# Early loads for the experts and paired score steps at the start of attention

## The chip, the cores and the metric

The kernel runs on one core of a Trainium2 chip. The metric is the device time of one execution in microseconds, the median of several runs; lower is better. The program computes in float32, and its matmuls take operands of type fp32r: a value is split into a high part, cast to fp32r, and a low part, the rest, and a product is the sum of three terms (high by high, high by low, low by high).

## The reference, cut to what matters

The whole is four residual layers on x of shape (2, 8, 256, 512): batches B, channels C, rows H, columns W. The first two matter here:

```python
# layer 0: attention of 8 heads per (batch, channel), 32 rows of a head, 512 positions
q = _rope(split_heads(_conv(_mcl(x, Wq, bq), q_conv_w, q_conv_b, 3)))
k = _rope(split_heads(_conv(_mcl(x, Wk, bk), k_conv_w, k_conv_b, 3)))
v = split_heads(_conv(_mcl(x, Wv, bv), v_conv_w, v_conv_b, 3))
qk = jnp.einsum('bceqd,bcekd->bceqk', q, k) / math.sqrt(h)
a = jax.nn.softmax(qk, axis=-1)
o = jnp.einsum('bceqk,bcekd->bceqd', a, v)
return _conv(_mcl(o, Wo, bo), o_conv_w, o_conv_b, 0)      # the "mixing"
# layer 1: one expert per channel, tokens are the rows, 512 -> 2048 -> 512
h = jax.nn.relu(jnp.einsum('etm,ehm->eth', xe, fc1_weight) + fc1_bias)
o = jnp.einsum('eth,ehm->etm', h, fc2_weight) + fc2_bias
...
x = x + _L0_conv_ref(_gn(x), ...)
x = x + _L1_conv_ref(_gn(x), ...)
x = x + _L2_conv_ref(_gn(x), ...)      # two sphere convolutions
x = x + _L3_conv_ref(_gn(x), ...)
```

`_gn` is a group norm, so each layer needs the statistics of all that the layer before wrote.

## The kernel before, in words

The program (`program`) runs stages one after the other. Each is a block of five instruction streams (SP for loads, TensorE, VectorE, ScalarE, GpSimd) that wait for each other by semaphores; all engines leave a block together. A `Scope` holds the tiles and semaphores of a stage, and on leaving it a small block lets GpSimd clear the semaphores.

The stages are: `front` (q, k, v projections to memory); for each batch `conv_qkv` and `attention`; `project_mix` (output projection and mixing of channels, adds x, writes x1); `group_stats`; `experts`; two sphere convolutions. Tiles that several of the first stages use are in `Shared`: `pt` (8192 columns), `qk` (high and low, four slots), `ts`, `tq`.

**Attention** works in 16 groups g (half a channel each: four heads), eight steps n per group, two heads j per step. The scores of a step (`scores`, L818) run 11 steps (`LEAD`) ahead of its key products: VectorE finds their row maximum (`maximum`, L968), entry by entry, e = 2(n+11)+j. Scores go to three banks `ps_a` (`RING`), e % 3; a step waits until the banks it needs were reduced. From step 0 on, each step also does `keys` (L828, into three banks `ps_c`, whose maximum is subtracted by a further matmul, L835), which ScalarE turns into exponentials (L908); three steps later `values` (L858) and `sums` (L866). At steps -4 and -2 the values and the split maxima of group 0 are transposed on TensorE into banks of `ps_c` (`turn_values` L841, `turn_maxima` L849), and ScalarE copies them out. VectorE splits the maxima of a group by a cast and a subtraction (L975, L977). GpSimd rotates q and k of the groups by five operations each (`rotate`, L782 to L791); group 0 is rotated mostly by `conv_qkv` (there GpSimd, ScalarE L633, GpSimd L627).

**The mixing** has 16 iterations n (`NN`; eight quarters-of-rows q for each batch): TensorE projects (L1067) one iteration ahead and mixes (L1080); ScalarE evacuates to the high and the whole value (L1104) and issues the stores of the iteration two before (L1095); GpSimd makes the low part (L1120); VectorE adds the rows of x (`r`, loaded by SP two iterations ahead, L1056) and takes statistics (L1136, L1140). Results `y` have two buffers.

**The experts** begin with loads on SP: the biases `b1T`, the tokens `xa` of expert 0 (two loads), then weights `f1` and `f2` in parts of 1 MB (four parts of 512 rows per expert, two buffers each). TensorE transposes the tokens (L1243), ScalarE normalises them (L1300) after it has cast the first weights to their high part (L1306):

```python
high_first(0, 0)
act.wait_ge(prep, 2)
for r in range(WT):
    normalise(0, r, 0)
```

VectorE makes the low parts (L1348, L1353), then TensorE does `first` (L1253) and `second` (L1264).

Of the kernel before, what the change touches and what calls it, by code (L numbers as in the profile page):

```python
# [12 lines left out]
P = 128  # L13
# [18 lines left out]
TW = 96  # L32
# [523 lines left out]
class Shared:  # L556
# [123 lines left out]
def attention(nc, ctx, b, Q, rope, ad, eye, ahead_of_mix, shared):  # L680
# [43 lines left out]

    turn = {}
# [14 lines left out]
    with nc.Block() as block:  # L740
# [36 lines left out]
        @block.gpsimd  # L777
        def _(pool):
            def rotate(g):
                src = Q[:, 0:2, g % FH * C + g // FH, 0:W]  # L780
                cos, sin = (rope[:, k:k + 1, :].broadcast_to([P, 2, W]) for k in range(2))
                nc.gpsimd.tensor_tensor(tq[:, :], src, cos, ALU.mult).then_inc(rot, 1)  # L782
                pool.wait_ge(swap_in[g % 2], (g // 2 + 1) * 32)
                nc.gpsimd.tensor_tensor(ts[:, g % 2], ts[:, g % 2], sin, ALU.mult).then_inc(rot, 1)
                if g >= KEPT:
                    pool.wait_ge(filled, last_keys(g - KEPT))
                pool.wait_ge(rot, 4 * g - 2)
                nc.gpsimd.tensor_tensor(qk[0][:, g % KEPT], tq[:, :], ts[:, g % 2], ALU.add).then_inc(rot, 1)
# [12 lines left out]
            nc.gpsimd.memset(ones[:, :], 1.0).then_inc(set_up, 1)  # L801
            nc.gpsimd.memset(nmx[:, :, :, :, :].bitcast(F32), 0.0).then_inc(set_up, 1)
            pool.wait_ge(roped_first, 1)
            for g in range(1, KEPT):
                rotate(g)
            for g in range(NG):
                divide(g)
                if g + KEPT < NG:
                    rotate(g + KEPT)

        @block.tensor
        def _(pe):
            def scores(n, j, k):
# [4 lines left out]
                ins = nc.tensor.matmul(ps_a[:, e % RING], qk[a][rows, g % KEPT, 0, t * P:(t + 1) * P], qk[v][rows, g % KEPT, 1],  # L818
# [25 lines left out]
            def turn_maxima(g):  # L844
                e = turn["maxima", g]
                pe.wait_ge(split, g + 1)
                pe.wait_ge(emptied, e - RING + 1) if e >= RING else None
# [23 lines left out]
            for n in range(-LEAD, STEPS + AV_LAG):  # L871
                ahead = n + LEAD < STEPS
                if ahead:
                    if (n + LEAD) % PER_G == 0:
                        g = (n + LEAD) // PER_G
                        pe.wait_ge(roped if g else roped_first, g or 1)
                    if scored_at(n, 1) >= RING:
                        pe.wait_ge(maxed, scored_at(n, 1) - RING + 1)
                if 0 <= n < STEPS:
                    pe.wait_ge(emptied, max(turn["keys", n, 1] - RING + 1, turn["maxima", n // PER_G] + 1))  # L880
                for k in range(3):
                    for j in range(2):
                        if ahead:
                            scores(n, j, k)
# [14 lines left out]
        def _(act):  # L899
# [35 lines left out]

            for n in range(-LEAD, STEPS + AV_LAG + 1):
# [13 lines left out]
        def _(dve):  # L950
# [13 lines left out]
            def maximum(n, j):  # L964
# [3 lines left out]
                nc.vector.tensor_reduce(nm[:, g % 2, t, h:h + 1], ps_a[:, e % RING], AX_X, ALU.max, negate=True).then_inc(maxed, 1)  # L968
# [57 lines left out]
def project_mix(nc, ctx, x, Q, tiles, x1, t_out, shared):  # L1026
# [5 lines left out]
    g = Scope(nc, ctx, "pm")  # L1032
    NN = B * NQ
    wt, bias, cb, own, r = tiles.wt, tiles.bias, tiles.cb, tiles.own, tiles.r
    wkp = [g.sb(f"wk_{k}", [P, 2, 2, RQ * CQ], F32R) for k in ("high", "low")]
    mf, y = (shared.pt[:, k * 4 * W:(k + 1) * 4 * W].rearrange("p (n k w) -> p n k w", n=2, k=2) for k in range(2))
    mp = [g.sb(f"m_{k}", [P, 2, 2, W], F32R) for k in ("high", "low")]
# [12 lines left out]
    with nc.Block() as block:  # L1050
        @block.sync
        def _(sp):
            for n in range(2, NN):
                sp.wait_ge(summed, 2 * (n - 1))
                for half in range(2):
                    sp.dma_start(r[:, n % 2, half], mix_rows(x, n, half)).then_inc(r_in[n % 2], 16)  # L1056

# [65 lines left out]
        def _(dve):  # L1123
            flat = [a.rearrange("p k o f -> p (k o f)") for a in (wkp[0][:, :, :, :], wkp[1][:, :, :, :])]
# [29 lines left out]
def experts(nc, ctx, x1, fc1, b1, fc2, b2, x2, t_in, eye, t_out):  # L1154
# [5 lines left out]
    xa = g.sb("xa", [P, BF, W])  # L1160
    xf = g.sb("xf", [P, WT, BF * P])
    xT = [g.sb(f"xt_{k}", [P, 2, WT, BF * P], F32R) for k in ("high", "low")]
    f1 = g.sb("f1", [P, 2, CH, WT * P])
    f1p = [g.sb(f"f1_{k}", [P, 2, WT * P], F32R) for k in ("high", "low")]
    f2 = g.sb("f2", [P, 2, CH, W])
# [6 lines left out]
    b1T = g.sb("b1t", [P, C * HT])  # L1172
# [14 lines left out]
    prep, avg_set, b1_in, waited = g.sem("prep"), g.sem("avg_set"), g.sem("b1_in"), g.sem("waited")  # L1187
    xa_in, xr_in, f1_in, f2_in = g.sem("xa_in"), g.sem("xr_in"), g.sems("f1_in", 2), g.sems("f2_in", 2)
# [5 lines left out]
    with nc.Block() as block:  # L1194
# [5 lines left out]
        def _(sp):  # L1200
# [573 lines left out]
def program(nc, io, tab, out):  # L1774
# [10 lines left out]
    with ExitStack() as ctx:  # L1785
# [10 lines left out]
        t0 = g.stat_tiles("0")  # L1796
        t1 = g.stat_tiles("1")
        with ExitStack() as att:
            ga = Scope(nc, att, "at")
            T = ga.sb("taps", [P, 3, TW])  # L1800
            cb = ga.sb("cb", [P, 3, FH * C])
            rope = ga.sb("rope", [P, 2, W])
            shared = Shared(ga)
            z_in = ga.sems("z_in", CW_SLOTS)
            front(nc, io["x"], [io[f"L0_conv_W{j}"] for j in "qkv"], [io[f"L0_conv_b{j}"] for j in "qkv"], zd, t0,
                  T, io["conv_taps"], cb, io["conv_biases"], consts, rope, shared, z_in)
            Q = ga.sb("q", [P, 3, FH * C, QW])
            tiles = MixTiles(Q, io["x"], io, tab)
            for b in range(B):
# [6 lines left out]
        t2 = g.stat_tiles("2")
        with ExitStack() as c2:
            experts(nc, c2, x1, io["L1_conv_fc1_weight"], io["L1_conv_fc1_bias"], io["L1_conv_fc2_weight"],
                    io["L1_conv_fc2_bias"], x2, t1, eye, t2)
        t3 = g.stat_tiles("3")  # L1820
# [59 lines left out]
```

## Time and profile before

| | us |
|---|---|
| median of 3 runs | 2381.22 |
| lowest and highest run | 2380.99, 2385.71 |
| the profiled execution | 2378.19 |
| its span (first to last instruction) | 2376.2 |
| TensorE busy in it | 2136.6 (90%) |
| VectorE, ScalarE, GpSimd busy | 1387.1, 986.1, 1050.4 |

Times in the rows are microseconds from the start of the span. The difference between the profiled execution's time and its span lies around the instructions, at start and end. A row of a timeline merges neighbouring instructions of one kind; the bracket gives the idle time of the engine ahead of it and what ended it. In the rows PE is TensorE, PEld its weight load, DVE VectorE, ACT ScalarE, POOL GpSimd, and SPq and ACTq are DMA issues by SP and ScalarE.

### The profile page before, as it was taken

The numbers are of one execution on the slowest core, as the hardware profiler recorded it, in microseconds if no ns is written. First come the engines' busy times: TensorE is split into PE (matmuls) and PEld (weight loads), VectorE is DVE, ScalarE is ACT, GpSimd is POOL, SyncE is SP. The second block draws the span as 40 slices with busy tenths as digits, with TensorE's granted clock in tenths as the row PEclk, the third lists the DMA queues.
The fourth block names the chain that finished last, engine by engine and source line by source line (L and its number), as shares of the span: only waits on it lengthen the run. The fifth ranks groups of instructions, "written<-read, shape, count | busy, mean of one in ns | idle before, by whom it ended". The sixth has DMA issues, their size and how long they took to land. (4 is left out here: it accounts for less than half of the span.)

```text
span 2376.2 us, 36070 instructions
## 1 busy us (share of the span) xinstructions
PE 2136.6 (90%) x13392; PEld 1456.0 (61%) x13392; DVE 1387.1 (58%) x2090; ACT 986.1 (42%) x1815; POOL 1050.4 (44%) x700
## 2 busy tenths in 40 slices
PE   4999799999779999989599899999999958984998
PEld 3889544444764444434487787777877836663676
DVE  5444567775456777534344444534445459986995
ACT  2320055555005555533353454444535434523551
POOL 3430647762054777323132232322323338854894
PEclk9999799999878999999799999999999979997999
DMA  9567301110740000324424423334243157726782
GB/s 321 216 239 254 111 28 41 42 41 19 245 140 28 28 28 28 130 89 160 175 97 146 138 98 143 112 113 154 97 146 129 54 151 220 223 81 168 217 221 65
DMA packets 132946, 305.01 MB, mean 128 GB/s; under 512 B 16720, under 2 KB 28368, under 8 KB 124464
## 3 DMA queue, kind: packets, MB, share of 16 engines
q1 hardware_dynamic: 114608, 269.26, 34.5%
q10 hardware_dynamic: 18176, 33.56, 4.1%
q8 instruction: 105, 1.72, 0.3%
q14 instruction: 57, 0.47, 0.1%
HBM read 222.38 MB, written 67.80 MB: 122 GB/s over the span
## 5 line engine op out<-in xcount | busy, mean ns | idle before, releaser
L968 DVE TENSOR_REDUCE at_nm<-at_ps_a 128x1 f32<-128x512 f32 x512 | 326.1, 678 | 177.1 <-PE at_ps_a L818 177.1
L1392 POOL TENSOR_TENSOR ml_ht_low<-ml_hf,ml_ht_high 128x512 fp32r<-128x512 f32 x128 | 166.1, 1298 | 544.4 <-ACT ml_hf L1315 544.4
L1343 DVE TENSOR_TENSOR ml_f_low<-ml_f,ml_f_high 128x512 fp32r<-128x512 f32 x128 | 177.3, 1385 | 389.9 <-ACT ml_f_high L1318 389.9
L908 ACT ACTIVATE at_pt<-at_ps_c 128x512 f32<-128x512 f32 x512 | 277.9, 595 | 230.1 <-PE at_ps_c L835 230.1
L1314 ACT ACTIVATE ml_ht_high<-ml_ps_h,ml_b1t 128x512 fp32r<-128x512 f32 x128 | 88.2, 689 | 377.7 <-PE ml_ps_h L1253 316.9
L1264 PE MATMUL ml_ps_o<-ml_f_high,ml_ht_high 128*128 128x512 f32 x512 | 201.2, 393 | 20.4 <-DVE ml_f_low L1343 10.6
L1253 PE MATMUL ml_ps_h<-ml_xt_high,ml_f_high 128*128 128x512 f32 x512 | 205.5, 401 | 10.4 <-issue 7.0
L1253 PE MATMUL ml_ps_h<-ml_xt_low,ml_f_high 128*128 128x512 f32 x512 | 202.1, 395 | 0.0
L1253 PE MATMUL ml_ps_h<-ml_xt_high,ml_f_low 128*128 128x512 f32 x512 | 202.0, 395 | 0.0
L1264 PE MATMUL ml_ps_o<-ml_f_high,ml_ht_low 128*128 128x512 f32 x512 | 200.0, 391 | 0.0
L1264 PE MATMUL ml_ps_o<-ml_f_low,ml_ht_high 128*128 128x512 f32 x512 | 200.0, 391 | 0.0
L818 PEld LDWEIGHTS at_ps_a<-at_qk_high 32*128 32x128 f32 x512 | 51.3, 193 | 214.9 <-DVE at_nm L968 192.7
L818 PE MATMUL at_ps_a<-at_qk_high 32*128 32x512 f32 x512 | 139.3, 533 | 39.1 <-DVE at_qk_low L962 16.1
L646 PE MATMUL cv_ps_pc<-at_taps,at_pt 128*128 128x96 f32 x1248 | 145.2, 281 | 17.7 <-DMA at_pt<-z_scratch 12.8
L646 PEld LDWEIGHTS cv_ps_pc<-at_taps,at_pt 128*128 128x128 f32 x1248 | 144.9, 198 | 18.8 <-issue 13.7
L858 PE MATMUL at_ps_o<-at_pt,at_v 128*32 128x512 f32 x1024 | 137.8, 611 | 0.0
L866 PE MATMUL at_ps_r<-at_pt,at_ones 128*32 128x512 f32 x1024 | 136.3, 604 | 0.0
L982 DVE RECIPROCAL at_rsb<-at_rsb 128x256 f32<-128x256 f32 x64 | 110.9, 1740 | 41.4 <-ACT at_rsb L934 41.4
L828 PE MATMUL at_ps_c<-at_qk_high 32*128 32x512 f32 x512 | 130.7, 504 | 0.0
L450 PE MATMUL pj_ps_pz<-pj_wt_high,at_qk_high 128*128 128x512 f32 x448 | 115.5, 347 | 13.6 <-POOL at_qk_high L383 12.6
L1348 DVE TENSOR_TENSOR ml_f_low<-ml_f,ml_f_high 128x512 fp32r<-128x512 f32 x128 | 122.0, 953 | 9.2 <-ACT ml_f_high L1306 9.2
L664 DVE TENSOR_TENSOR at_q<-cv_ps_pc,at_cb 128x160 f32 (+1 forms) x312 | 76.8, 315 | 84.0 <-PE cv_ps_pc L646 84.0
(237 smaller groups left out, 5093.2 us busy)
## 6 DMA issues: line engine op xcount, KB each, us to landing
ml_f<-in_L_conv_fc_weight SPq DMA_DIRECT2D x64, 1024.0 KB, 4.9
at_pt<-z_scratch SPq DMA_DIRECT2D x104, 384.0 KB, 3.7
at_ts<-at_q SPq DMA_DIRECT2D x60, 256.0 KB, 2.5
z_scratch<-pj_z SPq DMA_DIRECT2D x32, 384.0 KB, 2.7
sa_xw<-x SPq DMA_DIRECT2D x36, 256.0 KB, 4.5
sb_xw<-x SPq DMA_DIRECT2D x36, 256.0 KB, 4.6
at_q<-in_x SPq DMA_DIRECT2D x32, 256.0 KB, 3.1
x<-at_pt ACTq DMA_DIRECT2D x32, 256.0 KB, 2.5
```

The lines of the kernel that those rows point to most:

```text
L646: ins = nc.tensor.matmul(pc[:, s, j, at:at + TW], Zc[:, z0:z0 + P], T[:, j], start=True, stop=True)
L818: ins = nc.tensor.matmul(ps_a[:, e % RING], qk[a][rows, g % KEPT, 0, t * P:(t + 1) * P], qk[v][rows, g % KEPT, 1], start=(k == 0), stop=(k ...
L828: nc.tensor.matmul(ps_c[:, e % RING], qk[a][rows, g % KEPT, 1, t * P:(t + 1) * P], qk[v][rows, g % KEPT, 0], start=(k == 0), stop=False)
L858: ins = nc.tensor.matmul(ps_o[h * DH:(h + 1) * DH, :], V[:, g % 2, t, h * DH:(h + 1) * DH], pt[:, t, h], start=(t == 0), stop=(t == WT - 1))
L866: ins = nc.tensor.matmul(ps_r[h * DH:(h + 1) * DH, :], ones[:, :], pt[:, t, h], start=(t == 0), stop=(t == WT - 1))
L908: nc.scalar.activation(pt[:, t, h], ps_c[:, e % RING], ACT.Exp).then_inc(emptied, 1)
L968: nc.vector.tensor_reduce(nm[:, g % 2, t, h:h + 1], ps_a[:, e % RING], AX_X, ALU.max, negate=True).then_inc(maxed, 1)
L1253: ins = nc.tensor.matmul(ps_h[:, s % 2], f1p[a][:, s % 2, k * P:(k + 1) * P], xT[x][:, p, k], start=(k == 0 and (a, x) == TERMS[0]), stop= ...
L1264: ins = nc.tensor.matmul(ps_o[:, q], hT[a][:, s % 2, q * P:(q + 1) * P], f2p[w][:, s % 2], start=(s == 0 and (a, w) == TERMS[0]), stop=(s ...
L1343: nc.vector.tensor_tensor(f2p[1][:, s % 2], f2[:, s // CH % 2, s % CH], f2p[0][:, s % 2].bitcast(F32), ALU.subtract).then_inc(f2_low, 1)
L1348: nc.vector.tensor_tensor(f1p[1][:, s % 2], f1[:, s // CH % 2, s % CH], f1p[0][:, s % 2].bitcast(F32), ALU.subtract).then_inc(f1_low, 1)
L1392: nc.gpsimd.tensor_tensor(hT[1][:, s % 2], hf[:, s % 2], hT[0][:, s % 2].bitcast(F32), ALU.subtract).then_inc(h_low, 1)
```

## The change

Attention: the scores of steps -11 to -2 go in five pairs of steps, in six banks (`ps_a` and the still unused `ps_c`), in the order of terms, so that four heads follow each other; step -1 and all later ones are as before. The transposes into `ps_c` wait until the scores in their bank were reduced. For group 1 the high part of q and k is made by ScalarE from the sum that GpSimd makes anyway.

Experts: `f1` and `f2` lie in `pt`, the tokens `xa` in `ts`, the biases in `tq`, the normalised tokens `xT` in `qk`; these tiles live until the experts end. The mixing loads parts 0 and 1 of both weights of expert 0 (iterations 8 and 10) and the biases (12) on SP, and after the last stores have landed the tokens; its own `mf` and `y` have tiles of their own, its `mp` and `wkp` lie in `qk`.

```diff
+        self.xa_in, self.b1_in, self.f1_in, self.f2_in = g.sem("xa_in"), g.sem("b1_in"), g.sems("f1_in", 2), g.sems("f2_in", 2)
+    def first_weights(self):
+        f1, f2 = (self.pt[:, k * 4096:(k + 1) * 4096].rearrange("p (s c w) -> p s c w", s=2, w=W) for k in range(2))
+    def first_tokens(self):
+        return self.ts[:, :, :, :].rearrange("p a b w -> p (a b) w"), self.tq[:, 0, 0:C * HT]
...
+    WIDE = 2 * (LEAD - 1)
+    def score_bank(e):
+        s = e % (2 * RING) if e < WIDE else e % RING
+        return s, (ps_a if s < RING else ps_c)[:, s % RING]
+    last_in, free_after = {}, {}
+    for e in range(2 * WIDE):
+        s = score_bank(e)[0]
+        free_after[e] = last_in.get(s, -1) + 1
+        last_in[s] = e
...
-                nc.gpsimd.tensor_tensor(qk[0][:, g % KEPT], tq[:, :], ts[:, g % 2], ALU.add).then_inc(rot, 1)
+                if g > 1:
+                    nc.gpsimd.tensor_tensor(qk[0][:, g % KEPT], tq[:, :], ts[:, g % 2], ALU.add).then_inc(rot, 1)
...
-                pe.wait_ge(emptied, e - RING + 1) if e >= RING else None
+                pe.wait_ge(emptied, e - RING + 1) if e >= RING else pe.wait_ge(maxed, last_in[RING + e] + 1)
...
-                    if scored_at(n, 1) >= RING:
-                        pe.wait_ge(maxed, scored_at(n, 1) - RING + 1)
+                    if n >= -1:
+                        pe.wait_ge(maxed, max(free_after[scored_at(n, j)] for j in range(2)) if scored_at(n, 1) < 2 * WIDE else scored_at(n, 1) - RING + 1)
+                    elif (n + LEAD) % 2 == 0:
+                        free = max(free_after[scored_at(m, j)] for m in (n, n + 1) for j in range(2))
+                        if free:
+                            pe.wait_ge(maxed, free)
+                        for k in range(3):
+                            for m in (n, n + 1):
+                                for j in range(2):
+                                    scores(m, j, k)
+                if n == 0:
+                    pe.wait_ge(maxed, last_in[2 * RING - 1] + 1)
...
+            act.wait_ge(rot, 3)
+            nc.scalar.copy(qk[0][:, 1], tq[:, :]).then_inc(rot, 1)
...
-    mf, y = (shared.pt[:, k * 4 * W:(k + 1) * 4 * W].rearrange("p (n k w) -> p n k w", n=2, k=2) for k in range(2))
+    mf, y = g.sb("mf", [P, 2, 2, W]), g.sb("y", [P, 2, 2, W])
...
+                if n in (NQ, NQ + 2):
+                    j = (n - NQ) // 2
+                    sp.dma_start(f1[:, j], fc1[0:1, j].rearrange("o p s m -> p (o s) m")).then_inc(shared.f1_in[j], 16)
+                    sp.dma_start(f2[:, j], fc2[0:1, j].rearrange("o p s m -> p (o s) m")).then_inc(shared.f2_in[j], 16)
+                if n == NQ + 4:
+                    sp.dma_start(b1T, b1).then_inc(shared.b1_in, 16)
+            for k in range(2):
+                sp.wait_ge(y_out[k], NN // 2 * 16 * 2)
+            for b in range(B):
+                sp.dma_start(xa[:, b * FH:(b + 1) * FH], x1[b, 0].rearrange("(h p) w -> p h w", p=P)).then_inc(shared.xa_in, 16)
...
-                    load_f1(e, j)
-                    load_f2(e, j)
+                    if not first or j >= 2:
+                        load_f1(e, j)
+                        load_f2(e, j)
...
-            sp.dma_start(b1T[:, :], b1).then_inc(b1_in, 16)
-            load_tokens(0)
-            with sp.Fori(0, C - 1) as e:
-                expert(e, False)
-            expert(C - 1, True)
+            expert(0, True, False)
+            with sp.Fori(1, C - 1) as e:
+                expert(e, False, False)
+            expert(C - 1, False, True)
```

## Rows read from the trace of the kernel before

**Rows 1.** Busy time by stretch: length, then busy us of each engine, clock, DMA.

```profile
267.50:294.67 27.17, 20.05 (x74) 10.57 (x75) 14.93 (x24) 2.45 (x3) 26.70 (x12) 0.50 0.16 59
307.10:325.35 18.25, 18.25 (x189) 7.70 (x186) 10.53 (x18) 10.58 (x20) 0.00 (x0) 1.00 0.01 2
1132.90:1161.50 28.60, 5.40 (x21) 4.01 (x21) 10.33 (x32) 9.91 (x20) 0.20 (x1) 0.56 0.54 204
```

**Rows 2.** Timeline of TensorE, opening of attention, first batch: start, us, work.

```profile
269.97 0.79 PE L818 MATMUL at_ps_a<-at_qk_high 32*128 32x512 f32 x2 [0.83 <-DVE at_nm L968]
...
272.40 0.80 PE L818 MATMUL at_ps_a<-at_qk_high 32*128 32x512 f32 x2 [0.78 <-DVE at_nm L968]
...
286.11 1.11 PE L841 MATMUL at_ps_c<-top_eye,at_q 128*128 128x128 f32 x4
...
294.67 0.79 PE L818 MATMUL at_ps_a<-at_qk_high 32*128 32x512 f32 x1 [0.78 <-DVE at_nm L968]
294.67 0.79 PE L828 MATMUL at_ps_c<-at_qk_high 32*128 32x512 f32 x1
...
297.52 0.76 PE L818 MATMUL at_ps_a<-at_qk_high 32*128 32x512 f32 x1 [0.78 <-ACT at_pt L908]
```

**Rows 3.** Timeline of VectorE in the same stretch.

```profile
269.22 1.29 DVE L968 TENSOR_REDUCE at_nm<-at_ps_a 128x1 f32<-128x512 f32 x2 [1.88 <-PE at_ps_a L818]
...
287.53 1.21 DVE L975 CAST at_nmx<-at_nm 128x16 fp32r<-128x16 f32 x1
...
296.35 1.29 DVE L968 TENSOR_REDUCE at_nm<-at_ps_a 128x1 f32<-128x512 f32 x2 [1.14 <-PE at_ps_a L818]
```

**Rows 4.** Timeline of GpSimd, end of the conv stage and first rotation.

```profile
260.28 2.04 POOL L627 TENSOR_TENSOR at_qk_low<-at_tq,at_qk_high 128x880 fp32r<-128x880 f32 x1 [1.03 <-ACT at_qk_high L633]
...
267.43 2.35 POOL L782 TENSOR_TENSOR at_tq<-at_q,at_rope 128x1024 f32<-128x1024 f32 x1 [3.13 <-DVE at_qk_low L962]
...
276.89 2.34 POOL L791 TENSOR_TENSOR at_qk_low<-at_tq,at_qk_high 128x1024 fp32r<-128x1024 f32 x1
```

**Rows 5.** Timelines from the end of the mixing to the experts' first matmul.

```profile
1136.78 0.24 DVE L1148 COPY pm_mvg<-pm_mv 128x8 f32<-128x8 f32 x2
1137.96 0.17 DVE L185 COPY top_st_a<-pm_mvg 128x8 f32<-128x8 f32 x1 [0.94 <-PEq L1050]
...
1143.83 0.17 DVE L1374 COPY ml_scale<-top_st_rstd 128x16 f32<-128x16 f32 x1 [1.34 <-PEq L233]
...
1144.32 0.94 SPq L1209 DMA_DIRECT2D ml_xa<-x  x2
...
1149.85 1.97 PE L1243 MATMUL ml_ps_t<-top_eye,ml_xa 128*128 128x128 f32 x8 [9.11 <-DMA ml_xa<-x]
...
1152.62 0.62 ACT L1306 CAST ml_f_high<-ml_f 128x512 fp32r<-128x512 f32 x1 [11.38 <-DMA ml_f<-in_L_conv_fc_weight]
1153.15 1.01 ACT L1300 ACTIVATE ml_xt_high<-ml_ps_t,ml_shift,ml_scale 128x256 fp32r<-128x256 f32 x2
...
1161.49 0.79 PE L1253 MATMUL ml_ps_h<-ml_xt_high,ml_f_high 128*128 128x512 f32 x1 [3.43 <-DVE ml_xt_low L1353]
```

**Rows 6.** Busy time in one short stretch after the last stores.

```profile
1137.00:1137.50 0.50, 0.00 (x0) 0.00 (x0) 0.02 (x1) 0.00 (x0) 0.00 (x0) 0.50 0.01 0
```

**Rows 7.** DMA issues: count, size, median us to landing; start of the experts, all experts.

```profile
ml_f<-in_L_conv_fc_weight SPq DMA_DIRECT2D x4, 1024.0 KB, 9.9
ml_xa<-x SPq DMA_DIRECT2D x2, 512.0 KB, 4.6
...
x<-ml_y ACTq DMA_DIRECT2D x14, 512.0 KB, 7.2
```

**Rows 8.** Timelines of VectorE and of ScalarE's DMA issues in the mixing.

```profile
1095.25 1.41 DVE L1136 SCALAR_TENSOR_TENSOR at_pt<-pm_ps_z,at_q 128x512 f32<-128x512 f32 x2 [3.83 <-PE pm_ps_z L1080]
...
1099.44 0.94 ACTq L1095 DMA_DIRECT2D x<-at_pt  x1
...
1108.29 1.41 DVE L1136 SCALAR_TENSOR_TENSOR at_pt<-pm_ps_z,at_q 128x512 f32<-128x512 f32 x2 [3.80 <-PE pm_ps_z L1080]
```

More of the change, by code:

```diff
@@ L882, in _ @@
                     for j in range(2):
-                        if ahead:
+                        if ahead and n >= -1:
                             scores(n, j, k)
@@ L1123, in _ @@
         def _(dve):
[L1124 removed]
+            flat = [a.rearrange("p k o f -> p (k o f)") for a in wkp]
             whole = tiles.wk
@@ L1151, in project_mix, with experts @@
                 pm[:, 0, 0], B * GROUPS, P, t_out, g.chain, own)
-def experts(nc, ctx, x1, fc1, b1, fc2, b2, x2, t_in, eye, t_out):
+def experts(nc, ctx, x1, fc1, fc2, b2, x2, t_in, eye, t_out, shared):
     g = Scope(nc, ctx, "ml")
@@ L1159, in experts @@
     NCH = HT // CH
-    xa = g.sb("xa", [P, BF, W])
+    (f1, f2), (xa, b1T) = shared.first_weights(), shared.first_tokens()
     xf = g.sb("xf", [P, WT, BF * P])
-    xT = [g.sb(f"xt_{k}", [P, 2, WT, BF * P], F32R) for k in ("high", "low")]
-    f1 = g.sb("f1", [P, 2, CH, WT * P])
+    xT = [a[:, :, :, :].rearrange("p s j w -> p (s j w)").rearrange("p (t r q) -> p t r q", t=2, r=WT) for a in shared.qk]
     f1p = [g.sb(f"f1_{k}", [P, 2, WT * P], F32R) for k in ("high", "low")]
-    f2 = g.sb("f2", [P, 2, CH, W])
     f2p = [g.sb(f"f2_{k}", [P, 2, W], F32R) for k in ("high", "low")]
@@ L1795, in program @@
             consts.append((bt[:, k:k + 1], io[f"L{k + 2}_conv_bias"].rearrange("(c o) -> c o", o=1).unsqueeze(0).broadcast_to([MAXROWS, C, 1])))
[L1796 to L1809, printed above, removed]
+        t0, t1, t2, t3 = (g.stat_tiles(str(k)) for k in range(4))
@@ new lines, in program @@
+        with ExitStack() as first_part:
+            shared = Shared(Scope(nc, first_part, "sh"))
+            with ExitStack() as att:
+                ga = Scope(nc, att, "at")
+                T = ga.sb("taps", [P, 3, TW])
+                cb = ga.sb("cb", [P, 3, FH * C])
+                rope = ga.sb("rope", [P, 2, W])
+                z_in = ga.sems("z_in", CW_SLOTS)
+                front(nc, io["x"], [io[f"L0_conv_W{j}"] for j in "qkv"], [io[f"L0_conv_b{j}"] for j in "qkv"], zd, t0,
+                      T, io["conv_taps"], cb, io["conv_biases"], consts, rope, shared, z_in)
+                Q = ga.sb("q", [P, 3, FH * C, QW])
+                tiles = MixTiles(Q, io["x"], io, tab)
+                for b in range(B):
+                    with ExitStack() as c2:
+                        conv_qkv(nc, c2, b, zd, T, cb, Q, rope, shared, z_in, tab)
+                    with ExitStack() as c2:
+                        attention(nc, c2, b, Q, rope, ad, eye, tiles.loads, shared)
@@ L1810, in program @@
                 with ExitStack() as c2:
-                    conv_qkv(nc, c2, b, zd, T, cb, Q, rope, shared, z_in, tab)
-                with ExitStack() as c2:
-                    attention(nc, c2, b, Q, rope, ad, eye, tiles.loads, shared)
+                    project_mix(nc, c2, io["x"], Q, tiles, x1, t1, shared, io["L1_conv_fc1_weight"], io["L1_conv_fc1_bias"], io["L1_conv_fc2_weight"])
             with ExitStack() as c2:
-                project_mix(nc, c2, io["x"], Q, tiles, x1, t1, shared)
@@ L1816, in program @@
[L1816 to L1820, printed above, removed]
+                experts(nc, c2, x1, io["L1_conv_fc1_weight"], io["L1_conv_fc2_weight"], io["L1_conv_fc2_bias"], x2, t1, eye, t2, shared)
         with ExitStack() as c2:
```

21 lines of the change are left out of this document (11 added, 10 removed).

## Prediction

> **What bounds the kernel now.** I read the table by stretch first, then the engines' timelines over the stretches that the diff touches, then the DMA issues.
>
> The table [rows 1] separates two kinds of time. Inside attention TensorE is busy for all 18.25 us of a typical group of eight steps, so there only fewer matmuls would help. But from the first score of the first batch to step 0 it is busy for 20.05 of 27.17 us, at a granted clock of 0.50, and between the last mixing matmul and the first matmul of the experts for 5.40 of 28.60 us. The whole program is a chain of stages with barriers, and TensorE is the engine that sets the pace of the three stages concerned. So a microsecond taken from these two kinds of gap comes off the total, unless a later wait takes it back. The second batch's opening repeats the first one's.
>
> *The opening of attention.* TensorE's timeline [rows 2] has a score step (two heads) at 269.97, at 272.40, and so on: 2.43 us each, whose idle part ends when VectorE's maximum is done. VectorE starts its two maxima 1.72 us after TensorE starts (267.50 to 269.22) and needs 1.29 us for both, about 0.65 each [rows 1, 3]. So a step is 1.68 of TensorE, 0.65 of the first maximum and 0.10 of handing over: with three score banks, step n+1 needs the bank that the first maximum of step n frees. Ten such steps, two small transposes and step -1 make the 27.17 us up to step 0 at 294.67.
>
> *The gap ahead of the experts.* In time order [rows 5]: VectorE ends its statistics at 1137.02, the next block starts at 1137.96, the experts' block at 1143.83. Only then are tokens loaded (1144.32); their transposes start at 1149.85. ScalarE however waits first for the first weights (1152.62, idle 11.38 before it), which were queued behind the tokens, and can normalise only from 1153.15. The first matmul follows 8.34 us later, at 1161.49. The weights end this gap; the tokens would end it about 2 us earlier.
>
> **The change part by part.**
>
> *A. Ten steps as five pairs.* A pair covers all four heads, in four of six banks. At step 0 two scores and two key products already run side by side, on four row groups, into four banks; VectorE's maximum starts 1.68 us after them, at 296.35 [rows 2, 3], the same as for two alone. I take that for a pair: 1.68. Pair i needs the first two maxima of pair i-1, so a cycle is 1.68 + 1.29 + 0.10 = 3.07 us for two steps, instead of 4.86. VectorE needs 4 x 0.645 = 2.58 of each 3.07, so it is not yet the limit.
>
> Worked through from 267.50: second pair at 267.50 + 1.72 + 1.29 + 0.10 = 270.61; fourth at 270.61 + 2 x 3.07 = 276.75. Now a new wait: the transposes of the values write a bank that scores have used, and wait for all four maxima of the fourth pair: 276.75 + 1.68 + 2.58 + 0.10 = 281.11. They take 1.11 [rows 2]; queued behind them on TensorE is the fifth pair: 282.22. The transposes of the maxima wait for its first maximum and lie beside the next ones; step -1 waits for its third: 282.22 + 1.68 + 1.94 + 0.10 = 285.94. Step 0 one old step later: 288.37 instead of 294.67. That is 6.3 us, twice (two batches): **12.6 us**. Bounds: 1.1 more or less if the transposes overlap with the pairs or those of the maxima don't, so 5.2 to 7.4 per batch.
>
> What could be late next: the fifth pair needs the second group's rotation from GpSimd. Five operations from 267.43, the last at 276.89 [rows 4], end at 279.2, ahead of 282.2. The diff also gives one of the five to ScalarE, which is idle there: in the conv stage the same hand-over (GpSimd, ScalarE cast, GpSimd) left GpSimd idle 1.03 us for 880 columns [rows 4], so 1.2 for 1024 against 2.35: the rotation ends at about 278.1 and the later ones 1.1 earlier. The third group's comes 11.8 later, at 290, and is wanted at step 5, after 300. This edit costs and gives nothing on the path; without it the margin would be 3.0 instead of 4.1 us. VectorE's cast of 16 maxima took 1.21 us [rows 3] for 16 columns, I assume because it waited for GpSimd. Now it falls at 281.0, and if it waits a whole GpSimd operation of 2.34 [rows 4] the maxima are split by 283.8, while the transposes that need them wait for a maximum until 284.6. Nothing.
>
> The clock. In the old opening TensorE is busy 74% (20.05 of 27.17) and the granted clock is 0.50, that is 1.2 GHz; a pair cycle keeps it busy 1.68 of 3.07, 55%. I price the pairs at that low clock, as step 0 is in the rows, and let the rise to 2.4 GHz come with the same step as before. The Trainium skill (TensorE: Matmul & The Clock Gate, Part 1: The HAM clock gate) says that the clock follows how busy the array has just been, and that short idle spells between groups of matmuls can let it fall back. By that rule a thinner opening might put the rise off, and the sum would shrink by the low steps added; it is a rival below.
>
> *B. The experts' first loads.* Four weight loads of 1 MB and the biases leave the start of the experts for the middle of the mixing, on SP's queue; there the high half of the first weights needs no wait. The tokens stay on the path's edge: SP waits for the last store of the mixing, then issues two loads. The DMA share is back to 0.01 from 1137.0 [rows 6], so SP issues at about 1137.2 and is done 0.94 later [rows 5], at 1138.15. This is inside the block that all engines leave together. VectorE's last instruction ended at 1137.02, and 0.94 later the next block ran; with SP last at 1138.15 everything behind moves by 1.0 (bounds 0 and 1.9, twice the issue). Tokens landed 4.6 us after issue [rows 7]: 1137.7 + 4.6 = 1142.3, hidden by the group statistics, which run to 1143.83 + 1.0. So the experts' block starts at 1144.8, the transposes at 1144.9, a quarter is turned by about 1145.9 (1.97 for two), ScalarE's weight cast (0.62) is done by then, and normalising starts at 1146.05 instead of 1153.15: **7.1 us**. From there on the old 8.34 us to the first matmul stay. Bounds: 8.1 without the delayed barrier; 4.4 if the tokens take the 9.9 us of the old weight loads [rows 7].
>
> The mixing that covers the loads: one iteration is 6.5 us (13.04 for two, 1095.25 to 1108.29), and VectorE is idle 3.8 of it waiting for TensorE [rows 8]. The stores of a result are issued at 1099.44 and their buffer is written again at 1108.29, 8.85 later; stores of twice that size, among weight loads in the experts, landed in 7.2 [rows 7]. The rows of x that queue behind two weight loads on SP are issued an iteration later and wanted 11.6 us after issue (1096.66 to 1108.29); 9.9 - 6.5 = 3.4 us of weights are then still ahead. So nothing stalls. The moved tiles (own tiles for the mixing, attention's for the experts) change no instruction's shape: nothing.
>
> *C. One more clearing block* behind the experts, since the shared tiles' scope now ends there: at most the 0.94 us from one block's last instruction to the next one's first [rows 5], at least nothing; I take **-0.3**.
>
> Sum: 12.6 + 7.1 - 0.3 = 19.4 us. The profiled execution took 2378.19 us, so 2358.8 on its scale. The median of the three runs is 2381.22, 3.0 above it; on that scale 2361.8, which I predict.
>
> **The rivals.**
>
> 1. *The gap ends on a new wait.* The tokens, now loaded alone, land late, or SP's issue holds the barrier by more. For it: they still depend on the last store. Against: 2.5 us of margin. If B gives only 2 us: 2366.9.
>
> 2. *The weights hold up the mixing.* If stores landed only behind a full set of loads, 9.9 + 7.2 = 17.1 us after issue, they would be 8.25 late; less the 3.8 of VectorE's idle, 4.4 per pair of loads, twice: 8.9 us, 2370.7. Against: rows 7, where stores among loads took 7.2 in all.
>
> 3. *Pairs don't run side by side.* At 2 x 1.68 a cycle is 4.75 against 4.86, and the new waits cost some 2 us per batch: 19.4 - 12.6 - 4 leaves 2.8, 2378.4. Against: step 0's four matmuls.
>
> 4. *Attention gives it back*, GpSimd's rotations ending last: only B and C remain, 2374.4. Against: the margins of 4 and 10 us above.
>
> 5. *The clock stays low, and the kernel is slower.* Place: the steps from 0 on. A step at the low clock is 2.85 us (294.67 to 297.52), one at the high clock 18.25 / 8 = 2.28: 0.57 each. It decides from 42 steps on (24.2 / 0.57), 21 per batch, 60 us at 1.2 GHz after step 0, against 12.4 before (294.67 to 307.10): some 2388. For it: the thinner opening. Against: the steps from 0 on are unchanged, and they raised the clock. The clock's rise may still move by a few low steps in either direction, some 2 us in all.
>
> **How the numbers follow.** Forecast 0.78; rivals 0.07, 0.06, 0.03, 0.03, 0.03 in that order. The forecast's own range: gains of A 10.4 to 14.8, B 4.4 to 8.1, C 0 to -0.9, clock 2 either way, so 11.9 to 24.9: 2356 to 2369. With the runs' spread (one was 4.5 above the median) I give 2355 to 2370, which takes in rival 1 and ends just short of rival 2. 0.2%, 4.8 us, is about what a measurement can tell from no change: faster 0.94 (forecast, rivals 1, 2, 4), same 0.03, slower 0.03.
>
> **What would show it.** Pairs right: step 0 about 20.9 us after the first score, four maxima in a row at 3.07 us per pair, a wait of the values' transposes for a maximum. Wrong if the pairs' matmuls come one after the other, or the rise of the clock moves by more than two steps. B right: no wait on a weight load, normalising about 1.25 us behind the start of the experts' block, the first matmul 21.5 us after the last mixing matmul ended (28.6 before); wrong if TensorE then waits for tokens. The mixing stays at 6.5 us per iteration, or rival 2 is at work.

## The result and the profile after

The changed kernel takes 2361.06 us (median of 4 runs, 2356.27 to 2367.82) against 2381.73 for the kernel before in the same comparison: a ratio of 0.9913, 95% interval 0.9892 to 0.9934, so 20.7 us off. The profiled execution took 2356.27 us, its span is 2354.2 (before 2376.2).

The table by stretch, after, for the rows of [rows 1]: the opening of attention in the first batch, a typical group of eight steps, the gap ahead of the experts.

```profile
266.84:287.28 20.44, 12.05 (x76) 6.51 (x76) 15.39 (x24) 3.50 (x4) 18.97 (x9) 0.50 0.14 53
299.45:317.70 18.25, 18.25 (x192) 7.60 (x188) 10.54 (x18) 10.59 (x20) 1.90 (x1) 1.00 0.00 1
1118.86:1140.36 21.50, 5.37 (x20) 4.01 (x21) 10.33 (x32) 10.03 (x20) 0.20 (x1) 0.57 0.21 73
```

The opening went from 27.17 to 20.44 us (20.43 in the second batch), the gap from 28.60 to 21.50; a full group still takes 18.25. That is 13.5 us for two openings and 7.1 for the gap, 20.6 of the span's 22.0. Of the rest, the first score came 0.65 us earlier and the part behind the experts took 1.1 less, in stretches that the diff hardly touches. That last part, which no edit here changes by more than 0.3 us, took between 462.6 and 469.9 us in the fourteen profiled executions, so a difference of a few us between totals says less than the stretches do. The clock stood at 0.50 all through the opening, as before, and a full group at 1.00 begins 12.17 us after step 0 (12.43 before).

TensorE's timeline of that opening, the start of pairs 2 and 4, then what follows, for [rows 2]:

```profile
269.91 0.79 PE L842 MATMUL at_ps_c<-sh_qk_high 32*128 32x512 f32 x2 [1.42 <-DVE at_nm L1004]
...
275.96 0.80 PE L842 MATMUL at_ps_a<-sh_qk_high 32*128 32x512 f32 x3 [1.37 <-DVE at_nm L1004]
...
280.18 1.11 PE L865 MATMUL at_ps_c<-top_eye,at_q 128*128 128x128 f32 x4 [2.56 <-DVE at_nm L1004]
281.23 0.79 PE L842 MATMUL at_ps_c<-sh_qk_high 32*128 32x512 f32 x2
...
283.75 1.09 PE L873 MATMUL at_ps_c<-top_eye,at_nmx 128*128 128x128 f32 x4 [0.87 <-DVE at_nm L1004]
284.85 0.80 PE L842 MATMUL at_ps_a<-sh_qk_high 32*128 32x512 f32 x2
...
287.28 0.79 PE L852 MATMUL at_ps_c<-sh_qk_high 32*128 32x512 f32 x1
```

Four scores start together, a pair follows a pair after 3.02 to 3.07 us, and the values' transposes (L865) wait 2.56 us for a maximum, with the fifth pair queued behind them. VectorE and GpSimd beside them, for [rows 3, 4]:

```profile
268.57 1.89 DVE L1004 TENSOR_REDUCE at_nm<-at_ps_a 128x1 f32<-128x512 f32 x3 [1.87 <-PE at_ps_c L842]
...
280.16 2.03 DVE L1011 CAST at_nmx<-at_nm 128x16 fp32r<-128x16 f32 x1
282.22 0.19 DVE L1013 TENSOR_TENSOR at_nmx<-at_nm,at_nmx 128x16 f32<-128x16 f32 x1
...
279.79 2.36 POOL L807 TENSOR_TENSOR sh_ts<-sh_ts,at_rope 128x1024 f32<-128x1024 f32 x1
```

VectorE's cast of 16 columns, 2.03 us long, ends at 282.19, where GpSimd's operation ends (282.15).

The gap ahead of the experts, in order of time, for [rows 5]:

```profile
1122.74 0.24 DVE L1195 COPY pm_mvg<-pm_mv 128x8 f32<-128x8 f32 x2
1123.45 0.90 SPq L1103 DMA_DIRECT2D sh_ts<-x  x2
1124.79 0.17 DVE L185 COPY top_st_a<-pm_mvg 128x8 f32<-128x8 f32 x1 [1.81 <-PEq L1087]
...
1130.78 1.94 PE L1287 MATMUL ml_ps_t<-top_eye,sh_ts 128*128 128x128 f32 x8 [3.19 <-ACTq L1335]
...
1130.78 0.62 ACT L1350 CAST ml_f_high<-sh_pt 128x512 fp32r<-128x512 f32 x1 [2.69 <-PEq L233]
1131.98 1.02 ACT L1344 ACTIVATE sh_qk_high<-ml_ps_t,ml_shift,ml_scale 128x256 fp32r<-128x256 f32 x2 [0.59 <-PE ml_ps_t L1287]
...
1140.36 0.79 PE L1297 MATMUL ml_ps_h<-sh_qk_high,ml_f_high 128*128 128x512 f32 x1 [3.45 <-DVE sh_qk_low L1397]
```

No wait on a DMA is left. SP's two token loads, issued inside the mixing's block, hold the next block back: it starts 1.81 us after VectorE's last work (0.94 before, and 0.93 in the kernel below that has the weights early but not the tokens). Normalising starts 1.30 us behind the experts' block (1130.68).

In the mixing one iteration is not like the others (VectorE's addition, to be set beside [rows 8]):

```profile
1068.10 1.41 DVE L1183 SCALAR_TENSOR_TENSOR pm_y<-pm_ps_z,at_q 128x512 f32<-128x512 f32 x2 [3.79 <-PE pm_ps_z L1127]
1076.40 1.41 DVE L1183 SCALAR_TENSOR_TENSOR pm_y<-pm_ps_z,at_q 128x512 f32<-128x512 f32 x2 [5.58 <-DMA x<-pm_y]
1081.16 1.41 DVE L1183 SCALAR_TENSOR_TENSOR pm_y<-pm_ps_z,at_q 128x512 f32<-128x512 f32 x2 [2.02 <-PE pm_ps_z L1127]
```

Here it waited 1.79 us longer, for a store that landed 10.5 us after its issue, among the weights (2.5 us where no weights are loaded); the next one waited 1.77 less, and the whole mixing took 99.5 us, as before.

### The profile page after: what moved, and what is told of

Its sections match the earlier page's. It is cut to its first block and busy times, and to the rows that moved or that the text cites. A ratio compares the mean times of both kernels' runs of the same rounds, so it can differ in the third digit from the quotient of the medians.

```text
span 2354.2 us, 36055 instructions
## 1 busy us (share of the span) xinstructions
PE 2117.8 (90%) x13392; PEld 1445.2 (61%) x13392; DVE 1388.0 (59%) x2090; ACT 989.0 (42%) x1817; POOL 1047.1 (44%) x698
## 5 line engine op out<-in xcount | busy, mean ns | idle before, releaser
L1387 DVE TENSOR_TENSOR ml_f_low<-sh_pt,ml_f_high 128x512 fp32r<-128x512 f32 x128 | 177.1, 1384 | 390.2 <-ACT ml_f_high L1362 390.2
L942 ACT ACTIVATE sh_pt<-at_ps_c 128x512 f32<-128x512 f32 x512 | 278.0, 595 | 230.4 <-PE at_ps_c L859 230.4
L1297 PE MATMUL ml_ps_h<-sh_qk_high,ml_f_high 128*128 128x512 f32 x512 | 205.6, 402 | 10.3 <-issue 6.9
L1297 PE MATMUL ml_ps_h<-sh_qk_low,ml_f_high 128*128 128x512 f32 x512 | 202.0, 394 | 0.0
L1297 PE MATMUL ml_ps_h<-sh_qk_high,ml_f_low 128*128 128x512 f32 x512 | 201.9, 394 | 0.0
L656 PE MATMUL cv_ps_pc<-at_taps,sh_pt 128*128 128x96 f32 x1248 | 146.1, 282 | 17.8 <-DMA sh_pt<-z_scratch 12.9
L656 PEld LDWEIGHTS cv_ps_pc<-at_taps,sh_pt 128*128 128x128 f32 x1248 | 145.8, 199 | 18.9 <-issue 13.8
L882 PE MATMUL at_ps_o<-sh_pt,at_v 128*32 128x512 f32 x1024 | 137.8, 610 | 0.0
L890 PE MATMUL at_ps_r<-sh_pt,at_ones 128*32 128x512 f32 x1024 | 136.3, 604 | 0.0
L852 PE MATMUL at_ps_c<-sh_qk_high 32*128 32x512 f32 x512 | 131.0, 505 | 0.0
L1308 PEld LDWEIGHTS ml_ps_o<-ml_f_high,ml_ht_high 128*128 128x128 f32 x512 | 96.4, 188 | 46.9 <-POOL ml_ht_low L1436 20.6
```

Of the source, the lines that this page charges most:

```text
L656: ins = nc.tensor.matmul(pc[:, s, j, at:at + TW], Zc[:, z0:z0 + P], T[:, j], start=True, stop=True)
L852: nc.tensor.matmul(ps_c[:, e % RING], qk[a][rows, g % KEPT, 1, t * P:(t + 1) * P], qk[v][rows, g % KEPT, 0], start=(k == 0), stop=False)
L882: ins = nc.tensor.matmul(ps_o[h * DH:(h + 1) * DH, :], V[:, g % 2, t, h * DH:(h + 1) * DH], pt[:, t, h], start=(t == 0), stop=(t == WT - 1))
L890: ins = nc.tensor.matmul(ps_r[h * DH:(h + 1) * DH, :], ones[:, :], pt[:, t, h], start=(t == 0), stop=(t == WT - 1))
L942: nc.scalar.activation(pt[:, t, h], ps_c[:, e % RING], ACT.Exp).then_inc(emptied, 1)
L1297: ins = nc.tensor.matmul(ps_h[:, s % 2], f1p[a][:, s % 2, k * P:(k + 1) * P], xT[x][:, p, k], start=(k == 0 and (a, x) == TERMS[0]), stop= ...
```

## The experiments

**The two halves.** Theory: A and B act in places of their own and add. Rival: part of one is given back where the other acts. One kernel has the new attention alone, one the new loads alone, one is the whole change again.

```diff
 # pairs_only: the new attention(), everything else as before
-                if n in (NQ, NQ + 2):
 # loads_only: the new loads, tiles and scopes, the old attention()
-                        for k in range(3):
-                            for m in (n, n + 1):
```

> Only the attention part of the change; tokens, weights and biases are loaded where the kernel before loads them. If the two parts are independent, as forecast: from the first score to step 0 20.4 us in each batch (27.2 before), from the last mixing matmul to the experts' first matmul 28.6 us as before, total 13.5 us less than before. Rival, attention gives the gain back later: the opening is shorter but the time from the first score of a batch to its last sums does not shrink, total within 3 us of before.

> Only the loads and tiles of the change; attention as before. If independent: opening 27.2 us, gap ahead of the experts 21.5 us (28.6 before), total 7.4 us less than before (7.1 for the gap, 0.3 lost to one more clearing block). Rival, the loads need the shorter attention: gap above 23 us, or mixing iterations above 6.6 us.

> The changed kernel once more, beside its two parts on one chip. If independent, its gain is the sum of the two others, 20.5 us, within what the runs' spread of some 10 us lets one see; by stage in the profile, openings of 20.4 us and a gap of 21.5 us.

Measured: pairs_only 2368.47 us, ratio 0.9935 [0.9918, 0.9952], openings 20.44 and 20.44, gap 28.55. loads_only 2376.28, 0.9972 [0.9960, 0.9983], openings 27.23 and 27.22, gap 21.50. whole_again 2358.14, 0.9890 [0.9871, 0.9909], against 2382.52 for before. In the stretches each half does all of its work and nothing in the other's place. The medians fell by 14.1, 6.2 and 24.4 us; the halves sum to 20.3, and the 4.1 between are less than the width of the last interval (9 us). In the profiled execution of loads_only the mixing took 101.0 us, 1.6 more (last section).

**Which load ended the gap.** Theory: weights and tokens stand in one queue, so moving one of them leaves the gap to the other. Rival: the weights alone are worth most of the 7.1 us.

```diff
 # weights_early: the tokens go back to the start of the experts
...
-            for b in range(B):
-                sp.dma_start(xa[:, b * FH:(b + 1) * FH], x1[b, 0].rearrange("(h p) w -> p h w", p=P)).then_inc(shared.xa_in, 16)
+            load_tokens(0)
             expert(0, True, False)
 # tokens_early: the weights go back
-                if n in (NQ, NQ + 2):
...
-            expert(0, True, False)
+            expert(0, False, False)
```

> The change without its early tokens: weights and biases come during the mixing, the tokens of expert 0 at the experts' start. The prediction says that without the weights the tokens end the gap some 2 us earlier: gap from the last mixing matmul to the first of the experts 26 to 26.5 us (28.6 before, 21.5 changed). Rival, the weights alone made the gain: 21.5 to 22.5 us.

> The change without its early weights: tokens and biases early, the first weights at the experts' start, first in the queue. ScalarE then waits for the first weights, 5 to 7 us behind the block's start: gap 25.5 to 27.5 us. Rival, early tokens alone made the gain: 21.5 to 22.5 us.

Measured: gaps of 26.17 us (2368.12 in all, one run) and 25.66 us (2362.92, one run). TensorE's first transposes and ScalarE's start in the kernel with the weights early:

```profile
1134.50 1.97 PE L1284 MATMUL ml_ps_t<-top_eye,sh_ts 128*128 128x128 f32 x8 [8.71 <-DMA sh_ts<-x]
...
1135.74 1.02 ACT L1341 ACTIVATE sh_qk_high<-ml_ps_t,ml_shift,ml_scale 128x256 fp32r<-128x256 f32 x2 [6.14 <-PE ml_ps_t L1284]
```

and with the tokens early:

```profile
1130.62 1.94 PE L1283 MATMUL ml_ps_t<-top_eye,sh_ts 128*128 128x128 f32 x8 [3.19 <-ACTq L1331]
...
1135.46 0.62 ACT L1346 CAST ml_f_high<-sh_pt 128x512 fp32r<-128x512 f32 x1 [7.52 <-DMA sh_pt<-in_L_conv_fc_weight]
```

Each alone is worth 2.4 to 2.9 us; together 7.1. Behind the other in the queue each is late; with one gone, the other still lands some 5 us after the block starts (first weights at 1135.46, issued from 1130.62).

**Do the weights hold up the mixing?** Rival 2, at twice the dose: all 4 MB in one iteration.

```diff
-                if n in (NQ, NQ + 2):
-                    j = (n - NQ) // 2
...
+                if n == NQ:
+                    for j in range(2):
...
```

> The change with all four weight loads (4 MB) at iteration 8 of the mixing instead of two and two. By the prediction's cover (VectorE idle 3.8 us per iteration, buffers free for 8.85 us) the mixing stays at 6.5 us per iteration, 104 to 105 us in all from the second mix, and VectorE never waits for a load or a store. Rival, the weights hold up the mixing: one or two iterations longer by 4 us or more, released by a load of x or a store of x1.

Measured: 2364.92 us (one run), gap 21.50, mixing 99.5. VectorE's additions there:

```profile
1069.90 1.41 DVE L1183 SCALAR_TENSOR_TENSOR pm_y<-pm_ps_z,at_q 128x512 f32<-128x512 f32 x2 [3.79 <-PE pm_ps_z L1127]
1079.06 1.41 DVE L1183 SCALAR_TENSOR_TENSOR pm_y<-pm_ps_z,at_q 128x512 f32<-128x512 f32 x2 [6.43 <-DMA x<-pm_y]
1086.26 1.41 DVE L1183 SCALAR_TENSOR_TENSOR pm_y<-pm_ps_z,at_q 128x512 f32<-128x512 f32 x2 [4.47 <-DMA at_q<-in_x]
1089.48 1.41 DVE L1183 SCALAR_TENSOR_TENSOR pm_y<-pm_ps_z,at_q 128x512 f32<-128x512 f32 x2 [0.49 <-PE pm_ps_z L1127]
```

VectorE was expected never to wait for a load or a store, but the mechanism of rival 2 is there: a store lands 2.64 us late, then rows of x 0.68 more, 3.32 in all. VectorE's idle 3.8 us takes it up within one iteration (0.49 left), so TensorE never waits for it.

**The hand-over of one rotation operation to ScalarE**, put back on GpSimd:

```diff
-                if g > 1:
-                    nc.gpsimd.tensor_tensor(qk[0][:, g % KEPT], tq[:, :], ts[:, g % 2], ALU.add).then_inc(rot, 1)
+                nc.gpsimd.tensor_tensor(qk[0][:, g % KEPT], tq[:, :], ts[:, g % 2], ALU.add).then_inc(rot, 1)
-            nc.scalar.copy(qk[0][:, 1], tq[:, :]).then_inc(rot, 1)
```

> The change, but GpSimd makes the high part of group 1 itself, as before. The prediction gives this edit nothing on the path: the rotation ends 1.1 us later, still some 2 us ahead of the fifth pair; opening 20.4 us in both batches. Rival, the hand-over is what lets the fifth pair start: opening 21 us or more, and the fifth pair waits for GpSimd.

Measured: 2363.07 us (one run), openings 20.90 and 20.90, so the hand-over does give 0.46 us per batch, though the fifth pair never waits for GpSimd. VectorE after the fourth pair, the fifth pair on TensorE, and GpSimd:

```profile
278.64 0.96 DVE L1008 CAST at_nmx<-at_nm 128x16 fp32r<-128x16 f32 x1
279.64 2.30 DVE L1010 TENSOR_TENSOR at_nmx<-at_nm,at_nmx 128x16 f32<-128x16 f32 x1
281.87 1.27 DVE L1001 TENSOR_REDUCE at_nm<-at_ps_c 128x1 f32<-128x512 f32 x2
...
279.71 0.79 PE L841 MATMUL at_ps_c<-sh_qk_high 32*128 32x512 f32 x2
...
277.23 2.34 POOL L805 TENSOR_TENSOR sh_tq<-at_q,at_rope 128x1024 f32<-128x1024 f32 x1
279.53 2.37 POOL L807 TENSOR_TENSOR sh_ts<-sh_ts,at_rope 128x1024 f32<-128x1024 f32 x1
```

The rotation is not late. But GpSimd's operations now end at other times (279.57, 281.90), and each of VectorE's two small operations lasts until such an end: 3.3 us for both, where 2.25 did with the hand-over. The fifth pair's first maximum starts 2.16 us behind the pair instead of 1.68: the 0.46.

**What is left in the opening.** Two edits, apart and together. *fill_opening* adds matmuls into a bank not yet in use, whose results nobody reads, to keep TensorE busy while it waits for maxima; *reorder* puts the values' transposes behind the fifth pair, the cast of the 16 maxima on ScalarE, and VectorE's subtraction behind the fifth pair's first two maxima; *best* has both, and 9 unread matmuls ahead of the experts' first.

```diff
 # fill_opening (in best too)
             pe.wait_ge(set_up, 3)
+            fill(6)                           # ahead of the first pair
...
+                        fill(8 if n == -5 else 4)   # behind each pair
...
+                if -1 <= n < AV_LAG:
+                    fill(3)
 # reorder (in best too)
+                if n == V_AT - PER_G + 1:
+                    turn_values(0)            # one step later
...
+            nc.scalar.copy(nmx[:, 0, :, :, 0:1].rearrange("p t h o -> p t (h o)"), nm[:, 0]).then_inc(halved, 1)
...
+                    if n + LEAD == PER_G:
+                        split_maxima(0)
```

> The change plus matmuls whose results are not used (440 columns, into the still unused bank of the products): six ahead of the first pair, four to eight behind each pair, three behind steps -1 to 2. Results are unchanged. If the low clock sets part of the opening's price: the granted clock rises inside the pairs, a pair cycle goes from 3.0 to about 2.5 us (then VectorE's four maxima are the limit), a step 0 to 3 from 2.85 to about 2.2; opening and steps 0 to 3 together 4 to 6 us shorter per batch, total 8 to 12 us under the changed kernel. Rival, the hand-overs alone set the pace: no gain, or up to 3 us lost per batch to the added matmuls.

> The change with the values' transposes behind the fifth pair instead of ahead of it, and ScalarE instead of VectorE casting the first group's maxima. The prediction named these transposes as the new wait of the opening (the fifth pair queued behind them): without it the fifth pair starts 3.0 us after the fourth instead of 5.3, and step 0 comes 1.5 us earlier in each batch, total 3 us under the changed kernel. Rival, VectorE or the split of the maxima is late next: step 0 less than 0.5 us earlier.

> Both of these edits, and nine matmuls with unused results between the token transposes and the experts' first matmul. If the clock and the order add: 10 to 16 us under the changed kernel, the granted clock high within 3 us of the experts' first matmul (5.7 us after it in the changed kernel). Rival: no better than the better of the two alone.

Measured against 2385.26 for before: fill_opening 2354.75 us, ratio 0.9873 [0.9849, 0.9898], openings 20.41 and 20.00; reorder 2360.39, 0.9903 [0.9879, 0.9926], openings 18.89 and 18.90; best 2342.06, 0.9827 [0.9800, 0.9854], openings 15.68 and 15.70. The reorder does what was expected. The fill alone gains hardly anything up to step 0 (0.03 and 0.43 us), though TensorE's granted clock there rises to 0.83. Behind step 0 it gains more: the first product with the values starts 29.1 us after the first score instead of 31.0, still short of the 4 to 6 us per batch that were expected. On top of the reorder it gains 3.2 us up to step 0. VectorE in the filled opening (both batches) and TensorE behind it:

```profile
277.96 1.40 DVE L1019 CAST at_nmx<-at_nm 128x16 fp32r<-128x16 f32 x1
279.39 2.30 DVE L1021 TENSOR_TENSOR at_nmx<-at_nm,at_nmx 128x16 f32<-128x16 f32 x1
...
689.80 2.12 DVE L1019 CAST at_nmx<-at_nm 128x16 fp32r<-128x16 f32 x1
691.95 2.27 DVE L1021 TENSOR_TENSOR at_nmx<-at_nm,at_nmx 128x16 f32<-128x16 f32 x1
...
282.43 0.63 PE L873 MATMUL at_ps_c<-top_eye,at_nmx 128*128 128x128 f32 x4 [1.90 <-DVE at_nm L1012]
283.53 0.77 PE L842 MATMUL at_ps_a<-sh_qk_high 32*128 32x512 f32 x2 [0.48 <-DVE at_nm L1012]
284.10 0.63 PE L842 MATMUL at_ps_a<-sh_qk_high,sh_qk_low 32*128 32x512 f32 x2
```

The two small operations now take 3.7 and 4.4 us, TensorE idles 1.90 us for the maxima behind them, and from 284.10 on its score matmuls are back at 0.63 us (0.39 in the pairs before). The four transposes at 282.43 still ran at the high clock: 0.63 us together, against 1.09 in the changed kernel. To test whether it is these operations or the place of the transposes, *fill_cast* keeps the transposes ahead of the fifth pair and takes the rest of the reorder; *best_no_handover* undoes the hand-over in the fastest version.

```diff
 # fill_cast = fill_opening, and of reorder the cast and the subtraction alone
 # best_no_handover = best, GpSimd making the high part of group 1 again, and
-            nc.scalar.copy(qk[0][:, 1], tq[:, :]).then_inc(rot, 1)
```

> The filled opening, with the cast of the maxima on ScalarE and the subtraction behind the fifth pair's first two maxima, but the values' transposes still ahead of the fifth pair. If VectorE's two small operations (1.40 + 2.30 us in the first batch of the filled kernel, 2.12 + 2.27 in the second) are what kept the fill from paying: transposes at 11.9 us after the first score and 0.6 long, fifth pair at 12.5, its third maximum done at about 16, step 0 at 17.5 to 18.1 us, against 20.0 to 20.4 with the fill alone and 15.7 with the transposes moved too. If the place of the transposes is what counts, it stays at about 20.

> The fastest version with the whole of the second group's rotation back on GpSimd. There the fifth pair waits for the rotation, which ends 10.8 us after the first score; in the kernel without the hand-over it ended 11.85 after. So if the rotation is now on the path, the opening takes 1.05 us more, 16.7 instead of 15.7, and up to 19 if VectorE's subtraction then waits for a GpSimd operation; if the hand-over still only changes when GpSimd's operations end, it stays at 15.7 plus at most 0.5.

Measured: fill_cast 2350.93 us (one run), openings 17.96 and 18.54; best_no_handover 2339.62 (one run, its openings 16.93 and 16.90). So both count: taking VectorE's cast away and moving its subtraction gives 2.4 and 1.5 us of the filled opening, and moving the transposes too gives another 2.3 and 2.8 (best). The waits for GpSimd had eaten a part of the fill, not all of it. ScalarE's cast takes 0.22 us and VectorE's subtraction 0.70 in fill_cast:

```profile
277.16 0.22 ACT L981 CAST at_nmx<-at_nm 128x16 fp32r<-128x16 f32 x1 [3.78 <-DVE at_nm L1014]
...
279.96 0.70 DVE L1024 TENSOR_TENSOR at_nmx<-at_nm,at_nmx 128x16 f32<-128x16 f32 x1
```

In best the opening runs at a granted clock of 0.97, VectorE is busy for 13.06 of 15.68 us, and the fifth pair waits for the rotation:

```profile
266.69:282.37 15.68, 13.82 (x102) 8.84 (x102) 13.06 (x23) 3.49 (x5) 14.27 (x7) 0.97 0.18 68
...
277.52 0.50 PE L842 MATMUL at_ps_c<-sh_qk_high 32*128 32x512 f32 x2 [0.46 <-POOL sh_qk_low L815]
```

There the hand-over is on the path: without it the fifth pair waits 0.95 us for the rotation and the opening takes 1.2 us more (the totals, one of 2339.62 against five from 2334.51 to 2348.88, are too far apart to show it). The span of best is 17.9 us below that of the change (2336.3 to 2354.2): the first product with the values starts 22.7 instead of 31.0 us after the first score, twice, 16.5 in all, while its mixing took 1.6 us more (last section). The experts took 750.4 us, 750.8 without the 9 matmuls: these bring nothing that can be told. They were to have the clock high within 3 us of the experts' first matmul; it was high there (0.39 us a matmul), but low again (0.63 us) from 1.6 to 4.6 us behind it.

## Why the prediction was right, and where it was not

The sum was 19.4 us; the profiled execution fell by 21.9 (2378.19 to 2356.27), the median by 20.7. That the median came out 0.7 us from the forecast (2361.06 for 2361.8) is partly luck: 1.7 of the span's 22.0 us lie in stretches for which the sum has no term, and the medians of the same two kernels differed by 20.7 us in one comparison and by 24.4 in the other.

**A, the pairs: 13.5 us, not 12.6.** The mechanism is the one described: four scores side by side and the new wait of the values' transposes. The terms were a little too large. The transposes of the values start 13.34 us after the first score (13.61 forecast: half of the difference lies in the cycles, 3.02 for 3.07, half in the four maxima and their handing over, 2.54 for 2.68), the fifth pair 1.05 behind them (1.11), step -1 another 3.62 (3.72), step 0 another 2.43 (2.43): 20.44 where 20.87 was forecast, 0.43 per batch. For step -1 the trace of the changed kernel shows no wait for its third maximum: it starts at 284.85, where the transposes of the maxima end (283.75 + 1.09) and that maximum is done too. In the filled opening, where these transposes end sooner, it does wait 0.48 us for it. Rival 3 (pairs one after the other) falls by the four scores at one time. Rival 4 falls because no wait for GpSimd stands in that opening and attention keeps the gain: from the first score to the last sums it is 7.2 and 6.1 us shorter in the two batches.

**"This edit costs and gives nothing on the path"** (the hand-over) failed by 0.46 us per batch. The margin of the rotation was rightly seen; what was missed is that GpSimd's timetable sets how long VectorE's two small operations last. The prediction assumed that wait for the cast (2.03 us came, 2.34 was allowed), but not for the subtraction behind it. Without the hand-over the opening took 20.90 us, so the forecast of 20.87 would have looked exact there: two errors, terms too large by 0.4 and a wait left out, would have cancelled.

**B, the loads: 7.1 us, as summed.** The barrier moved by 0.87 where 1.0 was taken (the prediction's own times, 1138.15 less 1137.02, give 1.13); normalising started 1.30 us behind the block's start, 1.25 forecast. That the sum is met to 0.1 us is in part luck: SP issued 0.47 us behind VectorE's end instead of 0.18, and the next block followed the issue by 0.44 instead of 0.94. "The weights end this gap; the tokens would end it about 2 us earlier" holds: each alone gave 2.4 to 2.9. Rival 1 falls: no wait for tokens.

**"So nothing stalls" in the mixing** was wrong as worded: a store landed late, by 1.79 us. The step that failed is its landing time, taken as 7.2 us at most from the experts; 10.5 came, and 8.85 was the cover. Its price on the path was nothing, since VectorE's 3.8 us of idle time [rows 8] covers it; rival 2 had the mechanism, with a landing of 17.1 us and so too high a price.

**C, the clearing block: 0.3, as taken.** The term was a choice between 0 and 0.94, so that it was met is luck. Before, 1.05 us lay idle ahead of VectorE's first work of the sphere convolutions; after:

```profile
1906.49 1.52 DVE L1656 COPY sa_wx<-top_taps 128x312 f32<-128x312 f32 x3 [1.34 <-PEq L233]
```

**The clock** did not move against step 0, so rival 5 falls (its time was too low besides: 60 us hold the 21 low steps that it adds per batch, not the 12.4 us that the kernel before has already). TensorE was busy for 12.05 of 20.44 us, less than before, and the granted clock rose at the same place. The Trainium skill's rule (TensorE: Matmul & The Clock Gate, Part 1: The HAM clock gate), that short idle spells can let the clock fall, did not show here, where it was low already. The trace of the filled opening agrees with it: there the clock was high until TensorE idled 1.90 and then 0.48 us, and low from 284.10 on.

## What to carry to other kernels

Two loads in one queue ahead of a stage are worth their time only when both are moved: look at what would end the wait next. An engine that waits for another's maximum can be fed wider (four banks instead of two) rather than faster. When an opening is to be shortened further, look for small operations of VectorE beside long ones of GpSimd first, and for the clock second: up to step 0 the reorder alone gave 1.5 us per batch here, the fill alone at most 0.4, the two together 4.7.

## What the runs showed of the hardware

A cast or subtraction of VectorE on these 16 columns in SBUF takes 0.18 to 0.30 us when GpSimd is idle or about to end, and up to 2.4 while GpSimd runs an operation of 2.35 us. In the fourteen traces there are 888 of them: 37 took longer than 0.4 us, and each of the 37 ended within 0.05 us of the end of a GpSimd operation. VectorE's maxima out of PSUM kept their 0.6 us beside the same operations. The Trainium skill (GPSIMD Engine Reference, 8. Key points) says that GpSimd shares its SBUF interfaces with VectorE and that VectorE instructions with two SBUF inputs or in a 2-port mode contend with it; the trace agrees for the subtraction, which has two inputs, with up to 2.1 us. The cast has one input and is held in the same way; in which mode it runs, no trace here shows.

The mixing took 99.4 to 99.5 us in most executions and 101.0 to 101.1 in four (loads_only, tokens_early, reorder, best). In the four TensorE's clock was low (1.2 GHz) for a spell in the last iteration; here the last eighth of loads_only by the table of stretches, and the first matmul of its last mixing step:

```profile
1120.00:1132.50 12.50, 10.46 (x55) 5.97 (x54) 5.39 (x8) 2.42 (x4) 4.75 (x2) 0.87 0.39 140
...
1128.90 0.55 PE L1101 MATMUL pm_ps_z<-sh_qk_high 128*128 128x512 f32 x1 [2.04 <-POOL sh_qk_low L1141]
```

The changed kernel's clock is 1.00 in every stretch of its mixing. Ahead of the spell TensorE was busy without a gap until it waited 2.04 us for GpSimd's low part, since the last iteration has no projection left to do meanwhile; the clock fell just behind that wait. But the same wait, 2.03 to 2.06 us long, stands at this place in all fourteen traces, and in the changed kernel the matmuls behind it (first at 1115.82) took 0.50 and then 0.39 us, where loads_only has 0.55 and then 0.63:

```profile
1115.82 0.50 PE L1127 MATMUL pm_ps_z<-sh_qk_high 128*128 128x512 f32 x1 [2.06 <-POOL sh_qk_low L1167]
```

So the same wait was followed by a low clock in four executions and by a high one in ten; what decides between the two stays open.
